# Two layer normalisations of a vision transformer: three slots each moved from ScalarE to VectorE

## The edit

In the second and third normalisation VectorE now does all five slots, in two parts (slots 0 and 1, then the rest), each part signalled by itself. The bias pieces `nm2` and `nm3`, ScalarE's pieces `norm2n` and `norm3n`, the tile `nm` and four semaphores are gone. The table has 1.4 us for VectorE's piece instead of 0.6 us, and the plan is computed from the changed table. TensorE's second transpose and GpSimd wait for VectorE's second part instead of for ScalarE. In front of the first of a unit's four head sums VectorE has one wait more, for its own earlier work.

```diff
--- before.py
+++ after.py
@@ -138,10 +138,8 @@
     "norm1a": "dve 1.6 | dve.norm1 sp.store-",
     "norm1b": "dve 2.7 | act.rs1 dve.norm1a",
     "rs2": "act .5 | dve.norm1b",
-    "nm2": "dve .15 | act.rs2",
-    "norm2n": "act 1.25 | dve.nm2",
-    "norm2": "dve .6 | act.rs2; pe .8 | dve.norm2 act.norm2n; act 1 | pe.norm2",
-    "ffn": "pool 3.1 | dve.norm2 act.norm2n",
+    "norm2": "dve 1.4 | act.rs2; pe .8 | dve.norm2; act 1 | pe.norm2",
+    "ffn": "pool 3.1 | dve.norm2",
     "ffn0a": "pe 1 | act.norm2 <pe.out1; act .9 | pe.ffn0a",
     "ffn0b": "pe 1 | pe.ffn0a; act .9 | pe.ffn0b act.ffn0a",
     "ffn1a": "pe 1 | pe.ffn0b; act .9 | pe.ffn1a act.ffn0b",
@@ -150,9 +148,7 @@
     "out1": "pe 2.8 | act.ffn1b pe.out0; dve .65 | pe.out1 dve.out0",
     "out": "dve 1.35 | dve.out1",
     "rs3": "act .5 | dve.out",
-    "nm3": "dve .15 | act.rs3",
-    "norm3n": "act 1.25 | dve.nm3",
-    "norm3": "dve .6 | act.rs3; pool 3.1 | dve.norm3 act.norm3n; pe .8 | dve.norm3 act.norm3n; act 1 | pe.norm3",
+    "norm3": "dve 1.4 | act.rs3; pool 3.1 | dve.norm3; pe .8 | dve.norm3; act 1 | pe.norm3",
     "moe1": "dve 2.2 | pool.norm3",
     "rsm": "act .5 | dve.moe1",
     "moe2": "dve 1.4 | act.rsm; pe .8 | dve.moe2; act .7 | pe.moe2",
@@ -426,7 +422,6 @@
         st = each("st", [D, SLOTN, 6])
         mv = each("mv", [D, SLOTN, 2])
         rs = each("rs", [D, SLOTN])
-        nm = each("nm", [D, SLOTN])
         sc = each("sc", [D, 16])
 
         P = [sb(f"P{i}", [D, HEADS, SEQ]) for i in range(XB)]
@@ -503,13 +498,9 @@
         ln_mv = signal("ln_mv", 2, 1)
         ln_ve = signal("ln_ve", 1, 1)
         ln_rs = signal("ln_rs", 1, 1)
-        nm2_in = signal("nm2_in")
-        nm3_in = signal("nm3_in")
-        ln_act = signal("ln_act")
-        ln_act3 = signal("ln_act3")
         ln_in = signal("ln_in", 2, 1)
-        z_half = signal("z_half")
-        n_half = signal("n_half")
+        z_half = signal("z_half", 2)
+        n_half = signal("n_half", 2)
         y_mid = signal("y_mid", 2)
         y_in = signal("y_in", 2)
         z_mid = signal("z_mid")
@@ -651,13 +642,11 @@
                                        ).then_inc(xc_in.sem, 1)
                 elif seg == "ffn":
                     pool.wait_ge(z_half.sem, z_half.at(it, n))
-                    pool.wait_ge(ln_act.sem, ln_act.at(it, n))
                     pool.tensor_tensor(nn[h][:], zn[h][:], row_(l, "g2"), ALU.mult).then_inc(z_mid.sem, 1)
                     pool.wait_ge(z_mid.sem, z_mid.at(it, n))
                     pool.tensor_tensor(nn[h][:], nn[h][:], row_(l, "bt2"), ALU.add).then_inc(z_in.sem, 1)
                 elif seg == "norm3":
                     pool.wait_ge(n_half.sem, n_half.at(it, n))
-                    pool.wait_ge(ln_act3.sem, ln_act3.at(it, n))
                     pool.tensor_tensor(xn[h][:, :, 0:D], nn[h][:], row_(l, "g3"), ALU.mult).then_inc(x_mid.sem, 1)
                     pool.wait_ge(x_mid.sem, x_mid.at(it, n))
                     pool.tensor_tensor(xn[h][:, :, 0:D], xn[h][:, :, 0:D], row_(l, "bt3"), ALU.add
@@ -676,13 +665,6 @@
                 else:
                     i = act.activation(dst, src, ACT.Identity, bias=bias, scale=scale)
                 i.then_inc(J.drained, 1)
-
-            def normalise(it, h, l, taken, source, dst, done):
-                act.wait_ge(taken.sem, taken.at(it, unit(h, l)))
-                for s in range(2, SLOTN):
-                    i = act.activation(dst[:, s, :], source[:, s, :], ACT.Identity, bias=nm[h][:, s:s + 1],
-                                       scale=rs[h][:, s:s + 1])
-                i.then_inc(done.sem, 1)
 
             def v_(l, name):
                 return vec[:, l, VEC[name]:VEC[name] + 1]
@@ -781,8 +763,6 @@
                     act.wait_ge(J.filled, J.nth)
                     ps = J.bank
                     act.copy(EcT[h][0:IMG, :], ps[0:IMG, 0:D]).then_inc(J.drained, 1)
-                elif seg == "norm2n":
-                    normalise(it, h, l, nm2_in, nn[h], zn[h], ln_act)
                 elif seg == "norm2":
                     for j in range(2):
                         evacuate(it, seg, h, l, f"T{j}", zT[h][:, cols(j)], v_(l, "bt2"), v_(l, "g2"))
@@ -794,8 +774,6 @@
                         ps = J.bank
                         act.activation(hT[h][:, f, cols(j)], ps[:, 0:width(j)], ACT.Relu,
                                        bias=v_(l, f"b1_{f}")).then_inc(J.drained, 1)
-                elif seg == "norm3n":
-                    normalise(it, h, l, nm3_in, r1[h], nn[h], ln_act3)
                 elif seg == "norm3":
                     for j in range(2):
                         evacuate(it, seg, h, l, f"T{j}", xT[h][:, cols(j)], v_(l, "bt3"), v_(l, "g3"))
@@ -880,10 +858,10 @@
                         ins = dve.bn_aggr(mv[h][:, s, :], st[h][:, s, :])
                     ins.then_inc(ln_mv.sem, 1)
 
-            def normalise(it, seg, h, l, taken, source, dst, halves=2):
+            def normalise(it, seg, h, l, taken, source, dst):
                 done = z_half if seg == "norm2" else n_half if seg == "norm3" else ln_in
                 dve.wait_ge(ln_rs.sem, ln_rs.at(rs_order[(it, ROOT[taken], h, l)], 0))
-                for j in range(halves):
+                for j in range(2):
                     for s in nat(j):
                         ins = dve.tensor_scalar(dst[:, s, 0:D], source[:, s, 0:D], mv[h][:, s, 0:1], rs[h][:, s:s + 1],
                                                 ALU.subtract, ALU.mult)
@@ -905,6 +883,8 @@
 
             def heads(it, n, h, t):
                 g = (n * TILES + t) % XB
+                if t == 0:
+                    dve.wait_ge(u_in.sem, u_in.at(it, n, 0))
                 dve.wait_ge(p_mul.sem, p_mul.at(it, n, t + 1))
                 dve.tensor_reduce(A8[h][:, t, :], P[g][:].rearrange("p h k -> p k h"), X, ALU.add).then_inc(a_in.sem, 1)
 
@@ -1054,16 +1034,8 @@
                     def ready(j):
                         dve.wait_ge(y_in.sem, y_in.at(it, n, j + 1))
                     statistics(it, seg, h, l, nn[h], ready)
-                elif seg == "nm2":
-                    dve.wait_ge(ln_rs.sem, ln_rs.at(rs_order[(it, "rs2", h, l)], 0))
-                    dve.scalar_tensor_tensor(nm[h][:], mv[h][:, :, 0], -1.0, rs[h][:], ALU.mult, ALU.mult
-                                             ).then_inc(nm2_in.sem, 1)
-                elif seg == "nm3":
-                    dve.wait_ge(ln_rs.sem, ln_rs.at(rs_order[(it, "rs3", h, l)], 0))
-                    dve.scalar_tensor_tensor(nm[h][:], mv[h][:, :, 0], -1.0, rs[h][:], ALU.mult, ALU.mult
-                                             ).then_inc(nm3_in.sem, 1)
                 elif seg == "norm2":
-                    normalise(it, seg, h, l, "norm1b", nn[h], zn[h], 1)
+                    normalise(it, seg, h, l, "norm1b", nn[h], zn[h])
                 elif seg in ("out0", "out1"):
                     j = int(seg[3])
 
@@ -1085,7 +1057,7 @@
                             dve.wait_ge(r3_in.sem, r3_in.at(it, n))
                     statistics(it, seg, h, l, r1[h], ready)
                 elif seg == "norm3":
-                    normalise(it, seg, h, l, "out", r1[h], nn[h], 1)
+                    normalise(it, seg, h, l, "out", r1[h], nn[h])
                 elif seg == "moe1":
                     dve.wait_ge(x_in.sem, x_in.at(it, unit(h, LAYERS - 1)))
                     dve.tensor_tensor(r1[h][:], starts[(it * STREAMS + h) % STARTS][:], xn[h][:, :, 0:D], ALU.add).then_inc(r0_in.sem, 1)
@@ -1189,11 +1161,9 @@
             def to_T(it, seg, h, l, src):
                 for j in range(2):
                     if seg == "norm2":
-                        half = (z_half, ln_act)[j]
-                        pe.wait_ge(half.sem, half.at(it, unit(h, l)))
+                        pe.wait_ge(z_half.sem, z_half.at(it, unit(h, l), j + 1))
                     elif seg == "norm3":
-                        half = (n_half, ln_act3)[j]
-                        pe.wait_ge(half.sem, half.at(it, unit(h, l)))
+                        pe.wait_ge(n_half.sem, n_half.at(it, unit(h, l), j + 1))
                     else:
                         pe.wait_ge(ln_in.sem, ln_in.at(in_order[(it, "init2" if seg == "init" else seg, h, l)], 0, j + 1))
                     J = job(it, seg, h, l, f"T{j}")
```

## The program it belongs to

```python
def _ln(x, g, b):
    m = x.mean(-1, keepdims=True)
    v = ((x - m) ** 2).mean(-1, keepdims=True)
    return (x - m) * jax.lax.rsqrt(v + EPS) * g + b
...
for d in range(DEPTH):
    ...
    x = _ln(x + sa, g1[d], bt1[d])
    x = _ln(x, g2[d], bt2[d])
    h = jax.nn.relu(jnp.einsum('ble,fe->blf', x, W1[d]) + b1[d])
    ff = jnp.einsum('blf,ef->ble', h, W2[d]) + b2[d]
    x = _ln(x + ff, g3[d], bt3[d])
```

## Where the time went without the edit

| | |
|---|---|
| time, median of 3 runs | 1257.93 us (1255.97 to 1258.72) |
| profiled execution, its own time | 1256.99 us |
| its span in the profile | 1255.2 us |
| TensorE matmuls, busy | 1059.4 us (84%), x7576 |
| VectorE (DVE), busy | 851.4 us (68%), x3096 |
| ScalarE (ACT), busy | 844.1 us (67%), x3545 |
| GpSimd (POOL), busy | 427.9 us (34%), x403 |
| mean granted TensorE clock | 0.906 |
| ScalarE's three slots, second normalisation, line 683 | 40.8 us, x96 |
| ScalarE's three slots, third normalisation, line 683 | 40.8 us, x96 |
| chain that ended last, by engine | PE 45%, DVE 27%, ACT 21%, issue 4% |

### Profiler output for the unedited kernel

The page is one execution under the profiler, slowest core; times in us unless marked ns, Lnnn a source line. Parts: engine busy times, 40 slices in busy tenths (PEclk is TensorE's granted clock), DMA queues, the critical chain, the costliest instruction groups (busy, mean ns, idle before and its releaser), DMA issues.

```text
span 1255.2 us, 24000 instructions
## 1 busy us (share of the span) xinstructions
PE 1059.4 (84%) x7576; PEld 843.7 (67%) x7576; DVE 851.4 (68%) x3096; ACT 844.1 (67%) x3545; POOL 427.9 (34%) x403
## 2 busy tenths in 40 slices
PE   6999898887788787999999976687878797599998
PEld 5777776555666565878987854465656565477886
DVE  0376767878888888966554548777888787963221
ACT  0456586879899997656546276878899997543321
POOL 1122344435545554411122043335454544310000
PEclk9999998889999999999999987787999998796856
DMA  9743222100000000121111100000000000000000
GB/s 352 296 155 111 84 78 78 39 1 1 1 2 2 2 1 2 40 78 49 39 48 48 48 1 1 1 1 1 1 2 2 1 2 1 1 1 4 14 1 18
DMA packets 14003, 50.42 MB, mean 40 GB/s; under 512 B 1975, under 2 KB 8376, under 8 KB 9144
## 3 DMA queue, kind: packets, MB, share of 16 engines
q1 hardware_dynamic: 11960, 42.85, 9.6%
q10 hardware_dynamic: 1920, 6.05, 1.3%
HBM read 46.76 MB, written 2.13 MB: 39 GB/s over the span
## 4 chain that ended last, share of the span: by engine, by line
PE 45%; DVE 27%; ACT 21%; issue 4%; DMA 2%; POOL 1%; DVEq 0%; SPq 0%; ACTq 0%; POOLq 0%
ACT P L744 12%; PE ring L1341 8%; PE pp L1185 7%; DVE st L875 4%; DVE nn L1042 4%; PE ring L1329 3%; PE ring L1443 3%; DVE A L909 3%; PE ring L1432 3%; DVE nn L1050 3%; PE ring L1228 2%; DVE mx L935 2%; PE S L1245 2%; ACT hT L795 2%; PE ring L1421 2%
## 5 line engine op out<-in xcount | busy, mean ns | idle before, releaser
L744 ACT ACTIVATE P<-S,mx 128x65 f32<-128x65 f32 x1024 | 304.4, 323 | 54.6 <-DVE mx L935 53.6
L615 POOL TENSOR_TENSOR P<-P,sm 128x520 f32<-128x520 f32 x128 | 135.6, 1059 | 322.0 <-DVE sm L904 322.0
L744 ACT ACTIVATION_READ_ACCUMULATOR P<-S,mx 128x1 f32 x1024 | 219.8, 215 | 0.0
L1185 PE MATMUL pp<-wpm,pix 128*128 128x128 f32 x1152 | 154.4, 287 | 23.2 <-DMA pixr<-x_rest 13.3
L1341 PE MATMUL ring<-w2s,hT 128*128 128x128 f32 (+1 forms) x1280 | 165.2, 284 | 9.3 <-DVE LC L984 4.9
L1185 PEld LDWEIGHTS pp<-wpm,pix 128*128 128x128 f32 x1152 | 143.2, 199 | 35.9 <-issue 31.7
L1341 PEld LDWEIGHTS ring<-w2s,hT 128*128 128x128 f32 (+1 forms) x1280 | 147.9, 178 | 26.7 <-issue 17.1
L1329 PE MATMUL ring<-xT,w1s 128*128 128x264 f32 (+1 forms) x512 | 149.8, 420 | 7.1 <-ACT xT L677 2.2
L909 DVE TENSOR_REDUCE A<-P 128x65 f32<-128x520 f32 x128 | 137.6, 1075 | 13.8 <-POOL P L615 13.7
L1245 PE MATMUL S<-kX,qT 64*64 64x260 f32 x1024 | 91.0, 426 | 56.1 <-ACT P L744 47.0
L795 ACT ACTIVATE hT<-ring,vec 128x256 f32<-128x256 f32 (+1 forms) x256 | 109.2, 481 | 22.7 <-PE ring L1329 22.6
(11 more groups left out here) (163 smaller groups left out, 2120.1 us busy)
## 6 DMA issues: line engine op xcount, KB each, us to landing
pix<-x_main SPq DMA_DIRECT2D x32, 1152.0 KB, 5.0
out<-nn SPq DMA_DIRECT2D x16, 128.0 KB
row<-rows ACTq DMA_DIRECT2D x1, 1536.0 KB, 9.6
wpm<-wp_main SPq DMA_DIRECT2D x1, 1152.0 KB
w1s<-w ACTq DMA_DIRECT2D x1, 1024.0 KB, 15.5
w2s<-w ACTq DMA_DIRECT2D x1, 1024.0 KB, 19.4
ew1s<-ew ACTq DMA_DIRECT2D x1, 1024.0 KB, 25.2
ew2s<-ew ACTq DMA_DIRECT2D x1, 1024.0 KB, 25.8
```

The source lines that it names most:

```text
L615: pool.tensor_tensor(P[g][:], P[g][:], sm[g][:].unsqueeze(2).broadcast_to([D, HEADS, SEQ]), ALU.mult).then_inc(p_mul.sem, 1)
L744: i = act.activation(P[g][:, k, :], S[:, k // 4, SEQ * (k % 4):SEQ * (k % 4 + 1)], ACT.Exp, bias=mx[g][:, k:k + 1], accum_out=sm[g][:, k:k ...
L1185: mm(pp[:, 0:D], pix[i][:, k, :], wpm[:, k, :], start=(k == 0), stop=False)
```

## Measured

The edit cost 4.6% of the run time.

The changed kernel takes 1309.47 us (median of 3 runs, 1307.93 to 1316.5) against 1257.93 us: a ratio of 1.0458, 95% interval 1.0354 to 1.0561. It is slower by 51.5 us. Executions of one kernel differ with the TensorE clock granted to them, and one that took over 1.5% longer than the fastest of its kernel is left out of the ratios.

The account below looks back on a forecast made before the run. The prediction took ScalarE as the full engine between start-up and first experts: some ten units there gain 12 us, ten at 850 to 1100 us perhaps 2 us, nothing elsewhere. Sum 14 us, giving 1244 us, range 1222 to 1268 us.

Parts of the forecast that it names:

- the engine whose load sets the time of a unit: Between start-up and first experts: ScalarE, busy 23.50 of 25 us per unit (one stream, one layer), falls to 21.2 us.
- as full as ScalarE had been, 94%: In the full stretch: VectorE, raised to 22.4 us a unit, fills to 94%, giving 23.8 us a unit, 1.2 us less.
- The price of 0.27 us for one piece on VectorE: Second and third normalisation: three pieces moved to VectorE cost 0.82 us, 0.75 us net without the bias piece.
- the forecast's 1.37: VectorE's time for five normalisation pieces in a row, 1.37 us, from which 0.27 us a piece was taken.
- the forecast 48: VectorE's added busy time over the whole span: 1.5 us for each of 32 units, 48 us.
- add or take several us anywhere: Orders of all engines are planned anew, which can shift the time by several us; not counted in the 14 us sum.
- The strongest way to slower: Outside the full stretch VectorE already ends the waits: 22 units pay 1.5 us each; 1279 us worst, 1268 half hidden.
- the stretch in which ScalarE is full: Between start-up and first experts: some ten units (250 to 500 us) were to gain 12 us.

## Afterwards

### Why the prediction was wrong

The main cause: the edit changed two things, and each of them alone makes this kernel slower. First, the plan computed from the changed table gave every engine another order. With no work moved, and one assumed duration in the plan's table altered from 0.6 to 0.65 us, the kernel took 1305.8 us against 1253.0 (ratio 1.043), a loss as large as that of the whole change; with no work moved and other pacing constants it took 1278.7 against 1255.5 (1.019). With those same constants the changed kernel took 1283.1 us, so nearly half of its 51.5 us belongs to the particular order that it had. Second, the moved work lengthened a run of VectorE's work that was nearly tied with the path that set the length of a unit. With the old order kept and only the third normalisation moved to VectorE, the kernel took 1295.3 us against 1255.5 (1.030); with both moved in the old order it stayed 27 us or more above the kernel before.

The two costs do not add. The old split put into the new order, with ScalarE's pieces at places that no plan chose, took 1337.1 us, the new split in it 1309.5. Nor do the runs give one price for the split: under the other pacing constants the two splits differ by 4 us in total, less than their intervals tell apart, but by 25 us at the end of the last layer (1167.7 against 1142.6 us).

Point by point:

- The prediction took ScalarE, busy 23.5 of 25 us, for the engine whose load sets the time of a unit. This step failed: a unit's length was that of a cycle through TensorE, VectorE and ScalarE. With the second normalisation alone taken off ScalarE in the old order, ScalarE's busy time over five units fell from 117.0 to 111.8 us, and a unit still took 24.7 us against 24.8.
- It then let VectorE become as full as ScalarE had been, 94%, which gave 23.8 us a unit. This failed too, and with the wrong sign: the unit went to 30.3 us, with VectorE busy 88% of it, and in the old order with the third normalisation alone moved to 26.1, with VectorE busy 85%. VectorE's idle 16% before was not room for work. It lay in a few waits, for the softmax on ScalarE, and for the attention scores and the feed-forward sums on TensorE. The second normalisation lies by those waits: moved alone in the old order it left the unit at 24.7 us and cost 0.7% in all. The third lies in VectorE's unbroken run and cost 3.0%.

The same reading could have been made before the change, from the chain of one steady unit of the kernel before (start us, us, piece):

```profile
425.93 3.01 PE ring L1341 x24
...
429.75 0.93 DVE st L875 x5
...
431.74 2.48 ACT P L744 x16
434.22 1.14 ACT nn L683 x3
435.37 0.73 ACT hT L795 x2
...
436.57 2.42 ACT P L744 x16
...
439.02 0.20 DVE sm L904
```

ScalarE's three slots of the third normalisation are in it (1.14 us at 434.22); those of the second are not. And VectorE, beside that ScalarE part, waited for nothing but 0.18 us before 439.02. The two paths were nearly tied, so taking 1.14 us off one gains next to nothing, and work put on the other costs nearly all of its length. With the third alone moved, VectorE's pieces there took 2.09 us instead of 0.60, and the unit rose by 1.3 us (24.8 to 26.1).

- The price of 0.27 us for one piece on VectorE was right where GpSimd is quiet: five took 1.35 us, the forecast's 1.37. But with the third alone moved in the old order, its five took 2.09 us in each unit, since a GpSimd instruction starts among them, and at one spot of the changed kernel five took 4.22 us. Summing what each VectorE instruction took beyond the 20th percentile of its kind, where that is over 0.15 us, gives some 71 us in the trace before and some 101 us in the one after. Every instruction counted there, 88 before and 136 after, overlaps one of GpSimd's. The difference of 30 us is of the size of the 25 us by which VectorE's busy time rose above the forecast 48. The prediction had no term for it.
- The prediction said that the new plan could add or take several us anywhere, and its sum has nothing for it. The mechanism was named and its size missed: a new order cost 53 us with one number altered and 23 us with other pacing constants, in both cases with no work moved.
- The strongest way to slower was put outside the stretch in which ScalarE is full. It was inside as well: five units of the first round, from about 350 to 500 us of the span, alone lost 27 us.

Still open: how much of the 51.5 us is the lower TensorE clock. The mean granted clock fell from 0.906 to 0.883 and the same 7576 matmuls were busy 28.3 us longer. The fall comes with the kernel, as the kernel with only 0.65 written for 0.6 had 0.877 to 0.887 on a chip where the kernel before had 0.906 to 0.918. But no run separates the clock from the waits. In the old order the loss does not vanish at like clock: at 0.899 to 0.901 the kernel before took 1261.5 us, the one with the second normalisation moved 1266.7 and the one with the third moved 1288.1 (one execution each). The cost of the hold-ups by GpSimd was not isolated either: no run kept the third normalisation on VectorE and moved GpSimd's instruction away from it. And the wait added in front of the first head sum was never run by itself in the new order.

### What to carry to other kernels

Where a list scheduler fixes the order of all engines at build time, every edit of its table is two changes: the work, and a new draw of the order. Keep the order for the one, change only the order for the other, and compare both splits under several orders before crediting or blaming the split. One pair of orders, as here, is too few. An engine's idle share does not tell its room: find on the chain of one period where its waits are, since in the full stretch here work put beside them was free and work put elsewhere was not, and see whether the parallel path is tied before counting on relief.

### What the hardware showed that was not expected

A VectorE instruction whose record is 0.33 us long (0.27 us apiece in a row of five) took 1.07 to 1.69 us when GpSimd's work overlapped it: 2.09 us for five pieces instead of 1.35 with one GpSimd instruction of 1.09 us inside, and 4.22 us with two of 1.53 us and one of 1.05. Each time VectorE ends 0.3 to 0.6 us after GpSimd (441.77 against 441.42 us, 420.83 against 420.24). In the row of 2.09 us the piece that started just before GpSimd's instruction took its usual 0.34 us, the one that started just after it, at 440.44, took 1.07 us and ended at 441.51, and GpSimd's instruction took 1.09 us, near the 1.07 us that its kind took on average in the kernel before. The kernel before showed it too, in the tiny bias piece of the third normalisation, whose mean of 334 ns stood against a median of 155. The rows of `tensor_scalar` agree with the Trainium skill, "SBUF — State Buffer", section "Who interferes with whom": VectorE in a two-port mode, which `tensor_scalar` can enter, and GpSimd share a port pair, and the one that comes second blocks fully until the first is done.
